# Expert units of the first MLP pipelined across the attention bodies instead of drained in each

### Which function is being tuned?

```python
def _expert_ffn(x, w1, wg, w2):
    return jax.nn.silu(x @ w1) * (x @ wg) @ w2
output = _expert_ffn(x, Ws1, Wsg, Ws2)
...
for e in range(NUM_ROUTED):
    w_e = jnp.sum(topk_probas * (topk_idxs == e), axis=-1)
    output = output + _expert_ffn(x, W1[e], Wg[e], W2[e]) * w_e[..., None]
...
x = x + _L0_attn_ref(xn, ...) + _L0_ffn_ref(xn, ...)
```

### What does the change do?

The units form one pipeline over all four bodies. The list of slots has 48 entries; slot k now holds step k + 6 of the body, so unit 8 of a body is the first unit of the next, and the eighth unit's down projections fall into it. The first unit of all (slots -6 to -1) runs ahead of the loop: its first gate product before the router's logits are transposed back, its first elementwise product inside VectorE's routing. The loop runs three times and the last body stands behind it as straight code, in which the last six slots hold only what is left of the eighth unit. The second expert's weight split moves from the first score tiles to between the two steps that split queries and keys; its GpSimd parts go around the key and query transposes.

```diff
-SLOTS = 50
+SLOTS = 48
...
     experts(PLACES["split0"])
+    body.append(("w", 1))
     body.append(("split", 1))
     experts(PLACES["split1"])
+    body.append(("wl", 3))
     for g in range(HKV):
         body.append(("kt", g))
+    body.append(("wl", 4))
     for i in range(HQ // 2):
         body.append(("qt", i))
         if i in PLACES["qt"]:
             experts(1)
+        if i == 3:
+            body.append(("wl", 5))
...
-        for j, at in ((1, PLACES["w1"]), (2, PLACES["w2"])):
-            if n == at:
-                body.append(("w", j))
...
-            n, s = divmod(k, 6 if i == 0 else 4)
+            n, s = divmod(k + 6, 6) if i == 0 else divmod(k, 4)
...
-            elif n == 8:
-                todo = {0: [("hi", 15), ("lo", 15), ("down", 7, 0)],
-                        1: [("down", 7, 1), ("add", 7, 0), ("add", 7, 1)]}[s]
+            elif n == 8 and last:
+                todo = {0: [("lo", 15)], 1: [], 2: [("down", 7, 0)], 3: [("add", 7, 0)], 4: [],
+                        5: [("down", 7, 1), ("add", 7, 1)]}[s]
...
+        FFN_FIRST = range(-6, 0)
...
-        def dve_route(eng, f, link):
+        def dve_route(eng, f, link, between=None):
...
             link(eng.tensor_tensor(c1, other, mine, ALU.is_equal))
+            if between:
+                between()
...
-            with act.Fori(0, B) as b:
+            for k in FFN_FIRST:
+                expert_step(0, k, "act", act, 0)
...
+            for b, last in bodies(act):
...
-            dve_route(dve, 0, link)
-            with dve.Fori(0, B) as b:
+            dve_route(dve, 0, link, lambda: expert_step(0, -5, "dve", dve, 0))
+            for k in FFN_FIRST[2:]:
+                expert_step(0, k, "dve", dve, 0)
+            for b, last in bodies(dve):
...
-                        dve.wait_ge(XS[0]["acc_done"], 16 * b + 18)
+                        dve.wait_ge(XS[0]["acc_done"], 16 * b + (18 if last else 16))
...
             pe_front(pe, 0)
+            expert_step(0, FFN_FIRST[0], "pe", pe, 0)
             pe_logits_back(pe, 0)
+            for k in FFN_FIRST[1:]:
+                expert_step(0, k, "pe", pe, 0)
             pe.wait_ge(pool_set, 4)
             pe.wait_ge(weights_set, 1)
-            with pe.Fori(0, B) as b:
+            for b, last in bodies(pe):
```

More of the change, by code:

```diff
@@ L101 @@
 KEEP = 3
-SLOTS = 50
-PLACES = dict(w1=0, w2=32, start=1, qkv=1, rope=4, split0=5, split1=3, qt=(2, 5, 7), p1=(1, 3, 5, 7, 9),
+SLOTS = 48
+PLACES = dict(w2=32, start=1, qkv=1, rope=4, split0=5, split1=3, qt=(2, 5, 7), p1=(1, 3, 5, 7, 9),
               p0=0, negm=2, nt=2, av=1, ot=1, ao=2, wo=1)
@@ L139, in layer1_body @@
         body.append(("p1", n))
-        for j, at in ((1, PLACES["w1"]), (2, PLACES["w2"])):
-            if n == at:
-                body.append(("w", j))
-            if n in (at + 2, at + 5, at + 8):
-                body.append(("wl", 3 * j + (n - at - 2) // 3))
+        at = PLACES["w2"]
+        if n == at:
+            body.append(("w", 2))
+        if n in (at + 2, at + 5, at + 8):
+            body.append(("wl", 6 + (n - at - 2) // 3))
         if n % 11 in PLACES["p1"]:
@@ L434, in issued_before_p2 @@
         def issued_before_p2():
-            gates = ups = downs = 0
+            gates, ups, downs = 2, 2, 0
             for k in range(BEFORE_P2):
[L438 to L441, removed]
+                gates += k % 6 in (0, 3)
+                ups += k % 6 in (1, 4)
+                downs += k % 6 in (2, 5)
             return gates, ups, downs
@@ L568, in expert_step @@
                     todo = [("lo", 2 * n - 1)] + todo
-                if s == 5 and n == 7:
-                    todo.remove(("hi", 15))
             for what, a, *r in todo:
@@ L838, in _ @@
             load_expert(sp, 0, B - 1, 1)
-            load_expert(sp, 0, B - 1, 2)
             place_negm(B - 1)
-            sp.wait_ge(XS[0]["split"], NE + 1)
+            sp.wait_ge(XS[0]["split"], NE)
             load_expert(sp, 1, 0, 0)
@@ L890, in _ @@
             act_route(act, 0)
+            for k in FFN_FIRST:
+                expert_step(0, k, "act", act, 0)
             act.wait_ge(rstd_ready, B + 1)
-            with act.Fori(0, B) as b:
+            for b, last in bodies(act):
                 for name, k in BODY1:
                     if name == "x":
-                        expert_step(0, k, "act", act, b)
+                        expert_step(0, k, "act", act, b, last)
                     elif name == "w":
-                        split_weights("act", act, 0, b, k)
+                        if k == 1 or not last:
+                            split_weights("act", act, 0, b, k)
                     elif name == "qkv":
@@ L1039, in _ @@
                 .then_inc(gates_set, 1)
-            with pool.Fori(0, B) as b:
+            for k in FFN_FIRST:
+                expert_step(0, k, "pool", pool, 0)
+            for b, last in bodies(pool):
                 for name, k in BODY1:
                     if name == "x":
-                        expert_step(0, k, "pool", pool, b)
+                        expert_step(0, k, "pool", pool, b, last)
                     elif name == "wl":
-                        split_weights("pool", pool, 0, b, k // 3, k % 3)
+                        if k < 6 or not last:
+                            split_weights("pool", pool, 0, b, k // 3, k % 3)
                     elif name == "rope":
@@ L1146, in _ @@
                     if name == "x":
-                        expert_step(0, k, "dve", dve, b)
+                        expert_step(0, k, "dve", dve, b, last)
                     elif name == "rope":
@@ L1352, in _ @@
                             return_banks(pe, b)
-                        expert_step(0, k, "pe", pe, b)
+                        expert_step(0, k, "pe", pe, b, last)
                     elif name == "qkv":
```

### What did one profiled run look like?

How to read it: one execution, slowest core, us unless ns; L and a number is a source line. 1 busy time by engine, 2 the same in 40 slices (tenths; PEclk the granted TensorE clock), 3 DMA queues, 4 the chain that set the end, 5 groups by cost and what they waited for, 6 DMA issues and landing times.

```text
span 860.9 us, 15570 instructions
## 1 busy us (share of the span) xinstructions
PE 779.6 (91%) x5208; PEld 613.3 (71%) x5208; DVE 557.1 (65%) x1099; ACT 381.9 (44%) x686; POOL 368.7 (43%) x307
## 2 busy tenths in 40 slices
PE   4789989889989889989889989698999999999996
PEld 2577746777845777845768755566888888888886
DVE  7877823577833477832487842548786687776846
ACT  4353275343266343266343266353535435344432
POOL 5523433343433243333254323213544544776756
PEclk9999999999999999999999999899999999999999
DMA  6201010101010101010001000030100000000000
GB/s 229 86 1 38 2 40 1 52 1 37 1 40 1 47 6 37 1 40 2 3 1 37 1 21 2 30 142 19 37 18 18 18 1 1 3 24 25 1 26 25
DMA packets 11455, 23.97 MB, mean 28 GB/s; under 512 B 1985, under 2 KB 6657, under 8 KB 11137
## 3 DMA queue, kind: packets, MB, share of 16 engines
q1 hardware_dynamic: 10384, 22.19, 7.4%
q10 hardware_dynamic: 1008, 0.88, 0.3%
HBM read 16.57 MB, written 2.10 MB: 22 GB/s over the span
## 4 chain that ended last, share of the span: by engine, by line
PE 67%; issue 11%; DVE 10%; POOL 5%; ACT 3%; DMA 2%; SPq 1%; DVEq 0%; POOLq 0%; ACTq 0%
PE PS L421 41%; PE PS L1421 5%; PE PS L1390 4%; PE PS L1411 4%; PE PS L1552 2%; PE PS L1531 2%; PE PS L1388 2%; POOL hid_l L531 2%; PE PS L1375 1%; DVE hl L1288 1%; DVE hid_t L525 1%; DMA acc<-x_dram 1%; DMA qT<-negT 1%; DVE oTs L1204 1%; POOL rt L1051 1%
## 5 line engine op out<-in xcount | busy, mean ns | idle before, releaser
L531 POOL TENSOR_TENSOR hid_l<-hid_t,hid_h 128x512 fp32r<-128x512 f32 x96 | 132.3, 1378 | 282.7 <-ACT hid_h L518 282.4
L421 PE MATMUL PS<-xTh,Wh 128*128 128x512 f32 x384 | 164.5, 428 | 20.4 <-DVE hid_t L525 15.2
L421 PE MATMUL PS<-xTh,Wl 128*128 128x512 f32 x384 | 153.2, 399 | 0.0
L421 PE MATMUL PS<-xTl,Wh 128*128 128x512 f32 x384 | 152.2, 396 | 0.0
L518 ACT ACTIVATE hid_h<-hid_t 128x512 fp32r<-128x512 f32 x96 | 60.6, 632 | 175.9 <-DVE hid_t L525 142.9
L543 DVE SCALAR_TENSOR_TENSOR acc<-PS,comb,acc 128x256 f32<-128x256 f32 x256 | 108.8, 476 | 41.2 <-PE PS L421 37.5
L421 PE MATMUL PS<-Wh,hid_h 128*128 128x256 f32 x384 | 115.7, 301 | 6.5 <-POOL hid_l L531 6.5
L512 ACT ACTIVATE hid_t<-PS 128x512 f32<-128x512 f32 x96 | 57.1, 595 | 132.9 <-PE PS L421 132.7
L525 DVE TENSOR_TENSOR hid_t<-hid_t,PS 128x512 f32<-128x512 f32 x96 | 65.7, 685 | 77.2 <-PE PS L421 75.6
L1191 DVE TENSOR_REDUCE mx<-PS 128x1 f32<-128x384 f32 (+3 forms) x176 | 104.1, 635 | 8.6 <-PE PS L1390 8.3
L421 PE MATMUL PS<-Wl,hid_h 128*128 128x256 f32 x384 | 109.6, 285 | 0.0
(11 more groups left out here) (224 smaller groups left out, 1510.7 us busy)
## 6 DMA issues: line engine op xcount, KB each, us to landing
wraw<-w_ffn_dram SPq DMA_DIRECT2D x9, 768.0 KB, 4.3
wraw<-w_moe_dram SPq DMA_DIRECT2D x8, 384.0 KB, 3.1
acc<-x_dram SPq DMA_DIRECT2D x4, 512.0 KB, 7.5
xc_h<-xTh SPq DMA_DIRECT2D x4, 512.0 KB, 3.2
xc_l<-xTl SPq DMA_DIRECT2D x4, 512.0 KB, 3.8
traw<-w_tern_dram SPq DMA_DIRECT2D x1, 2048.0 KB, 9.5
out_dram<-yout SPq DMA_DIRECT2D x4, 512.0 KB, 2.9
wq<-w_qkv_dram SPq DMA_DIRECT2D x1, 1024.0 KB, 5.0
```

The costliest lines, as they stand in the source:

```text
L421: ins = eng.matmul(psum, lhs, rhs, start=first and n == 0, stop=last and n == 3 * len(pairs) - 1)
L531: eng.tensor_tensor(hid_l[n % 2][m][:, :], hid_t[h % 2][:, :], hid_h[n % 2][m][:, :].bitcast(F32), ALU.subtract).then_inc(s["lo_done"], 1)
```

### How fast was the old version?

| | |
|---|---|
| time, median of 3 | 863.56 us (862.98 to 864.66) |
| profiled execution | 862.67 us, span 860.9 us |
| TensorE busy | 779.6 us (91%) |
| VectorE busy | 557.1 us (65%) |
| ScalarE busy | 381.9 us (44%) |
| GpSimd busy | 368.7 us (43%) |
| TensorE share of the chain that ended last | 67% |

### What happened to the run time?

New time over old: 0.9917, so faster.

The changed kernel takes 856.88 us (median of 4, 854.24 to 857.76) against 863.34 us before: a ratio of 0.9917, 95% interval 0.9892 to 0.9942. It is faster by 6.5 us; 11.8 us had been forecast, with a range of 845 to 858 us that holds the time.

The account below looks back on a forecast made before the run. TensorE was taken to bound the first layer's four attention bodies, its waits being the winnable time. Three seams gain 11 us, the start loses about 5, the tail gains about 6: together about 12 us, so 851.5 us, range 845 to 858.

Parts of the forecast that it names:

- the tail: Last body's end: loses the same four blocks and the drain, bares the chain to the output projection; about 6 us gained.
- the start: Before the first key transposes: first unit runs while VectorE routes, delays QKV projection and rotary embedding; about 5 us lost.
- the three seams: Between bodies: 4.5 us lost at each seam's front, 0.5 to 1 us back; about 3.7 us gained each, 11 us.
- wait of 1.63 us at the loop's end: Second of TensorE's three waits at a seam between two bodies; named at 1.63 us, with no gain counted from it.
- The stretch behind: 31 us behind the seam: takes some 3 us of matmuls without growing by them; VectorE's adds and ScalarE's copy cost 0.5 to 1 us.
- the clock: TensorE's clock behind the seam, mean 0.94 before, should stay up once the moved down projections fill the wait.
- the 2.56 us wait: TensorE's wait for a product VectorE makes only after the rotary embedding; some 3 us of moved down projections fill it.
- The slower side that was feared: Adds, weight copy and GpSimd parts cost over 4.5 us per body and first unit delays routing: about 868 us, chance 0.06.

### Why was the prediction right in its direction and nearly twice too large?

**The main cause of the outcome.** The pipelined units do remove TensorE's waits at the seams and in the tail, and that is the gain: with all bodies as straight code in both kernels it is 7.9 us (855.9 to 847.9). In the kernel as it stands part of it goes to the loop, whose jump now stops TensorE twice and lets its clock fall: straight code alone makes the changed kernel 9.0 us faster (856.9 to 847.9). Of these, 6.9 us come as well with the loop kept and sixteen instructions that do nothing ahead of it (850.0 us), which take the second stop away.

**The steps that failed.** Of the 12 us forecast the profile shows 4.9. Two terms of the sum were mis-sized: the start lost 10.7 us and not 5, and the three seams gained 7.2 us and not 11; the tail gave 2.3 us more than forecast. That the time still lies within the range is in part luck: the two terms alone, 9.6 us, would put the time at 861 us, past the range's end of 858, and the tail gave some of it back.

**The seams: the price of the loop's end.** The prediction named the kernel before's wait of 1.63 us at the loop's end, let nothing of it change, and expected 3.7 us from each seam. The two seams inside the loop gave 1.5 and 0.8 us, the one into the straight body 5.0. Taken apart, the first seam after against the straight last seam (us):

| part of the seam | inside the loop | straight |
|---|---|---|
| output projection to the body's first gate block | 6.72 | 5.79 |
| that gate block, six matmuls | 3.12 | 1.39 |
| QKV projection | 5.51 | 4.16 |
| on to the first query transposes | 23.09 | 22.91 |

The 4.2 us between the two are a stop of 0.82 us, one of 1.30 us inside the gate block, and for the most part of the rest the lower clock behind them, 0.81 on the mean of 9 us. That the second stop depends on where the code lies was shown by shifting it: with three more instructions ahead of the loop it came one matmul earlier, and with sixteen it was gone, the seams took 126.3 and 126.4 us instead of 129.3 and 129.8, and the kernel 850.0 us. Against the kernel before (130.8 and 130.5 us) these two seams then gain 4.5 and 4.2 us, more than the 3.7 forecast. The change itself had put the first unit's code ahead of the loop and so moved the loop's start; that it came to lie where a second stop follows is chance. The Trainium skill, "Runtime: NRT & Kernel Launch", section "Instruction fetch mechanics", describes a stall for a branch out of the code held. The traces agree as to the stop at the jump, 0.82 us here.

**Right: what the pipelining does at a seam.** From the output projection to the next body's first gate block the kernel before took 12.04 us (148.67 to 160.71), the changed one 5.79 us in straight code; 4.5 us had been forecast, and the rest is the 1.6 us wait that straight code does not have. The stretch behind took in some 3 us more of matmuls and grew from 22.27 to 22.91 us; 0.5 to 1 us had been forecast. With straight code in both kernels a seam is 3.5 us shorter, against 3.7 forecast.

**Half right: the clock.** It was to stay up, since the 2.56 us wait goes. In the stretch from the end of the QKV projection to the query transposes it does, at 1.00 over 23 us. The kernel before has 0.92 there:

```profile
166.00:188.70 22.70, 19.15 (x99) 15.24 (x98) 18.23 (x23) 9.56 (x19) 12.56 (x7) 0.92 0.12 46
```

It fell one stage earlier, behind the stops.

**The start: a loss twice as large.** Forecast were 5 us, measured 10.7. The forecast named four blocks of matmuls, 5.6 us, put them into a stretch where TensorE idles 5.9 us, and took 5 us of loss from the delay behind them. The first body now does 8.5 us more of matmuls before its query transposes: the four blocks of 1.41 us, and two of 1.43 us, down projections that fill the empty slots of the first body too and that the forecast's sum for the start leaves out. None of it fell into idle time on balance: TensorE idled 5.9 us before (24.56 busy of 30.5) and 6.4 us after (34.69 of 41.10). The stretch before, and two waits after:

```profile
27.50:58.00 30.50, 24.56 (x132) 19.38 (x131) 24.53 (x40) 13.82 (x27) 12.12 (x9) 1.00 0.17 61
```

```profile
34.53 0.50 PE L426 MATMUL PS<-xTh,Wh 128*128 128x512 f32 x1 [1.70 <-ACT hid_t L516]
...
44.10 0.44 PE L426 MATMUL PS<-wa_h,xc_h 128*128 128x384 f32 x1 [1.45 <-ACT vaug L911]
```

New waits took the old ones' place: 1.70 us for the first silu, which ScalarE makes behind the router's exponential and a table load of 1.28 us, and 1.45 us for ScalarE, which walks its steps in order and stood at a product that VectorE made only behind its routing. Putting that product inside the routing brought the first query transposes forward by 2.0 us and the kernel to 854.2 us. Another 2 us or more are the clock. The stretch from 24 to 30 us in the profiled run after, and with all bodies straight, where the code up to here is the same:

```profile
24.00:30.00 6.00, 5.40 (x19) 2.61 (x17) 2.09 (x4) 1.71 (x4) 4.31 (x3) 0.72 0.41 126
...
24.00:30.00 6.00, 5.79 (x27) 3.64 (x28) 2.17 (x6) 1.12 (x4) 3.60 (x3) 1.00 0.40 131
```

With the clock at 1.00 there the first query transposes came at 65.9 us instead of 68.7, and at 66.7 us in the run with three instructions more ahead of the loop: a loss of 8.0 to 8.7 us, still more than the 5 forecast.

**Too small the other way: the tail.** 6 us forecast, 8.3 measured. Four blocks, the drain's two projections and its 1.36 us went, 9.9 us in all; the bared chain from the output transposes to the output projection gave back only two waits, 0.82 and 1.64 us. That makes 7.4 us; the other 0.9 us lie in smaller differences.

**The slower side that was feared.** The adds and the weight copy were to cost 4.5 us a body in that case. The copy cost more than the forecast's 0.5 to 1 us for everything: placing it behind the second split made the kernel 5.1 us faster, some 1.2 us a body by the last two seams. It was not its length alone: ScalarE's delay also pushed VectorE's subtraction for the key behind the start of a GpSimd subtraction, where it takes 1.51 us instead of 0.42. Moving the first add behind the product that TensorE waits for was worth 0.7 us a body.

**Not settled.** With its last body straight the kernel before took 3 us less at the median, where its seam shows 1.8; and the two straight kernels differ by 7.9 us at the median, where the marks in their profiles differ by 11 (start +7.2, seams -10.4, tail -7.5, rest -0.4). The clock's falls near the start come and go between executions of the same code; how much of these differences is due to them was not taken apart.

### What carries over to other kernels?

Code that a change puts ahead of a loop moves the loop's start, and with it what the jump costs: look for idle time put down to "issue" behind each jump, and try straight code or a shifted loop before judging the change. Fill idle time of one engine only after following, on every engine that walks its list in order, what stands behind the new step; here a product behind the routing held up ScalarE's copies. Where VectorE and GpSimd meet, half a microsecond of delay can cost one and a half.

With straight bodies, the copy behind the split, the product inside the routing and one add a slot later the kernel takes 837.7 us, 3% less than before (ratio 0.9707, interval 0.9680 to 0.9735).

### What did the runs show of the hardware that was not expected?

- Sixteen instructions that do nothing, ahead of a loop, made the kernel 6.9 us faster (856.9 to 850.0 us): the second stop of 1.30 and 1.85 us behind the two jumps went, and with it a fall of TensorE's clock.
- TensorE's clock fell behind two stops of 0.82 and 1.30 us with 1.4 us of matmuls between them: a 384-column matmul then took 0.52 us instead of 0.34.
- A VectorE subtraction of 128x256 took 0.42 us when it started 0.07 us ahead of a GpSimd subtraction, and 1.51 us when it started 0.57 us behind one; in the second case it ended 0.27 us after GpSimd did.
- Behind a jump the stop ended 2.3 us after a 16 KB transfer on the instruction queue had started (166.6 to 168.88 us); with the loop's start shifted by sixteen instructions the same transfer cost no stop.
